# Layer norm statistics of chunks 4 to 7 and the angles' rounding moved to ScalarE, the norm's offset to GpSimd

### Which function is being tuned?

```python
xn = (x - mean(x, -1)) / sqrt(var(x, -1) + 1e-5)
ctrl = xn @ W_ctrl + b_ctrl           # ug, ang, cand, q, k, v, a, be, og
# q, k, v: causal convolution of 4 taps, silu; q, k scaled to length 1
cos_a, sin_a = cos(ang), sin(ang)
for t in range(256):                  # the recurrence
    rot  = rotate(vec @ W_block, cos_a[t], sin_a[t])
    vec  = upd[t] * rot + (1 - upd[t]) * cand[t]
    S    = alpha[t] * S + beta[t] * outer(k[t], v[t] - S @ k[t])
    read = S @ q[t]
s = (concat(rms(read), rms(vec)) @ W_out + b_out) * sigmoid(og)
g = silu(ffn(xn))                     # gate, up, silu(gate) * up, down
out = x + s * g
```

### What does the change do?

`ln_moments` on ScalarE takes the place of the statistics and the square root for the chunks 4 to 7: four Copy activations that add up -x/128 for each row, four Square activations that add up (x - mean)^2, then the square root. VectorE keeps the reciprocal, now in slot 10. `ln_offset` makes the offset on GpSimd, between the rounding of the quantised x and that of h. The rounding of the angles to whole turns (adding and taking away 12582912) becomes two Identity activations on ScalarE for the chunks 3 to 7, right behind the copy of the angles out of PSUM. The period of chunk 0 stays as it was. The new functions, and what changes in the order:

```diff
+LN_ACT, ANG_ACT = 4, 3
...
+            def ln_offset(ch):
+                c, p = num(ch), ch[1]
+                pool.wait_ge(s["ln_rstd"], 2 * c + 1)
+                g.tensor_tensor(ln_sd[p][:, :, 2], ln_sum[p][:, :, 0], ln_sd[p][:, :, 1], MUL).then_inc(s["ln_rstd"], 1)
...
                     h_scaled(ch)
                     x_round(nxt)
+                    if has(c, 3):
+                        ln_offset(nxt3)
                     h_round(ch)
...
+            def ln_moments(ch):
+                c, p = num(ch), ch[1]
+                n = c - LN_ACT
+                act.wait_ge(x_in, 64 * c + 64)
+                act.wait_ge(s["ln_rstd"], 2 * c - 2)
+                act.wait_ge(s["qhp"], 4 * (c - 3))
+                scrap = HM[:, 0:512].rearrange("q (g d) -> q g d", g=NG)
+                for t in range(NG):
+                    a.activation(scrap[:, t, :], X[:, t, :], ACT.Copy, scale=-1.0 / D, accum_out=ln_sum[p][:, t, 0:1])\
+                        .then_inc(s["ln_mean"], 1)
+                act.wait_ge(s["ln_mean"], NG * n + NG)
+                for t in range(NG):
+                    a.activation(scrap[:, t, :], X[:, t, :], ACT.Square, bias=ln_sum[p][:, t, 0:1], scale=1.0,
+                                 accum_out=ln_sum[p][:, t, 1:2]).then_inc(s["ln_var"], 1)
+                act.wait_ge(s["ln_var"], NG * n + NG)
+                a.activation(ln_sd[p][:, :, 0], ln_sum[p][:, :, 1], ACT.Sqrt, bias=eps[:, 0:1], scale=1.0 / D).then_inc(s["ln_std"], 1)
+
+            def angle_round(ch):
+                c = num(ch)
+                act.wait_ge(s["pj_evac"], 8 * c + 4)
+                a.activation(YN[:, :], YA[:, :], ACT.Identity, bias=eps[:, 4:5], scale=1.0).then_inc(s["n_high"], 1)
+                act.wait_ge(s["n_high"], c - ANG_ACT + 1)
+                a.activation(YN[:, :], YN[:, :], ACT.Identity, bias=eps[:, 5:6], scale=1.0).then_inc(s["n_ready"], 1)
...
                         evac_qkv(nxt2, 1)
                         evac_ang(nxt2)
+                        angle_round(nxt2)
                     silu_gate(ch, 3)
...
                         vec_sqrt(prv2)
                     if has(c, 3):
-                        ln_sqrt(nxt3)
+                        ln_moments(nxt3)
                     reads_sqrt(prv)
...
                 v.reciprocal(ln_sd[p][:, :, 1], ln_sd[p][:, :, 0]).then_inc(s["ln_rstd"], 1)
+                if c >= LN_ACT:
+                    return
                 dve.wait_ge(s["ln_rstd"], 2 * c + 1)
                 v.scalar_tensor_tensor(ln_sd[p][:, :, 2], ln_mv[p][:, :, 0], -1.0, ln_sd[p][:, :, 1], MUL, MUL)\
...
-                elif m == 6 and has(c, 2):
-                    angle_round(nxt2)
                 elif m == 8:
                     h_scale(ch)
-                elif m == 9 and has(c, 3):
-                    ln_stats(nxt3)
-                    dve.wait_ge(s["ln_stats"], NG * num(nxt3) + NG)
-                    ln_aggregate(nxt3)
-                elif m == 10 and has(c, -2):
-                    vec_inv(prv2)
-                elif m == 11 and has(c, 3):
-                    ln_inverse(nxt3)
+                elif m == 10:
+                    if has(c, -2):
+                        vec_inv(prv2)
+                    if has(c, 3):
+                        ln_inverse(nxt3)
```

More of the change, by code:

```diff
@@ L54, in build @@
         ones_col = sb("ones_col", [128, 1])
-        eps = sb("eps", [128, 4])
+        eps = sb("eps", [128, 6])
         w_all = sb("w_all", [128, 928])
@@ L93, in build @@
         ln_sd = [sb(f"ln_sd{p}", [128, NG, 3]) for p in range(2)]
+        ln_sum = [sb(f"ln_sum{p}", [128, NG, 2]) for p in range(2)]
         XH, XM = sb("XH", [128, 512]), sb("XM", [128, 512])
@@ L158, in build @@
         zqk_st, zv_st, z_st = sem("qk_stored"), sem("v_stored"), sem("rest_stored")
-        names = ("ln_stats ln_aggr ln_std ln_rstd xn_ready pj_done pj_evac f_evac n_ready f_ready sc_ready "
+        names = ("ln_mean ln_var n_high ln_stats ln_aggr ln_std ln_rstd xn_ready pj_done pj_evac f_evac n_ready f_ready sc_ready "
                  "rc_done sq_ready ss_ready st_ready ri_ready prepb cq_ready reads_early rotated prod pred delta outer decay state gs "
@@ L671, in before @@
                 g.memset(eps[:, 2:3], 1e-6)
+                g.memset(eps[:, 4:5], ROUND_INT)
+                g.memset(eps[:, 5:6], -ROUND_INT)
                 g.memset(eps[:, 3:4], BINADE_0).then_inc(cst, 1)
@@ L693, in body @@
             def body(ch, c):
-                nxt, nxt2, prv, prv2 = move(ch, 1), move(ch, 2), move(ch, -1), move(ch, -2)
+                nxt, nxt2, nxt3, prv, prv2 = move(ch, 1), move(ch, 2), move(ch, 3), move(ch, -1), move(ch, -2)
                 if c == 0:
```

### What does the profiler show before the change?

The page is one execution under the profiler, slowest core; times in us unless marked ns, Lnnn a source line. Parts: engine busy times, 40 slices in busy tenths (PEclk is TensorE's granted clock), DMA queues, the critical chain, the costliest instruction groups (busy, mean ns, idle before and its releaser), DMA issues.

```text
span 531.1 us, 6001 instructions
## 1 busy us (share of the span) xinstructions
PE 378.3 (71%) x1311; PEld 226.6 (43%) x1311; DVE 463.9 (87%) x1756; ACT 229.8 (43%) x420; POOL 362.6 (68%) x284
## 2 busy tenths in 40 slices
PE   6969659458683797578867885789868385585625
PEld 2333244135233453435363643554555163264514
DVE  4846678935999999999999999999999999999972
ACT  2354653456236534555345434653364225133321
POOL 2350065639968975799658976888698959923951
PEclk9998869868986799769965898579858655566665
DMA  4154328102640545037411752064405410301233
GB/s 128 39 95 71 68 59 184 23 4 65 157 81 1 128 119 106 14 86 183 99 20 34 165 141 49 0 151 129 89 0 133 116 20 0 99 1 21 60 79 79
DMA packets 152106, 41.14 MB, mean 77 GB/s; under 512 B 135236, under 2 KB 150020, under 8 KB 152071
## 3 DMA queue, kind: packets, MB, share of 16 engines
q1 hardware_dynamic: 149326, 39.92, 32.9%
q10 hardware_dynamic: 2744, 0.85, 0.9%
HBM read 21.36 MB, written 18.09 MB: 74 GB/s over the span
## 4 chain that ended last, share of the span: by engine, by line
DVE 57%; PE 14%; POOL 12%; ACT 7%; issue 6%; DMA 2%; SPq 1%; ACTq 1%; DVEq 0%; POOLq 0%
DVE MP L1315 7%; DVE R L1206 6%; DVE S L1337 6%; DVE D_B L1320 6%; DVE D_B L1327 5%; DVE VP L1278 4%; DVE D_B L1285 3%; POOL PQ L566 3%; PE PJ L1547 3%; DVE S L1345 3%; DVE D_B L1139 2%; PE PJ L1559 2%; DVE ln_sd L1132 2%; DVE HID L1166 2%; PE GATE_B L1585 1%
## 5 line engine op out<-in xcount | busy, mean ns | idle before, releaser
L1547 PE MATMUL PJ<-XC,w_tap 128*128 128x512 f32 x192 | 92.6, 629 | 4.5 <-ACT XC L804 4.1
L566 POOL TENSOR_TENSOR PQ<-S,Q 128x2048 f32<-128x2048 f32 (+4 forms) x25 | 73.4, 2969 | 3.5 <-DVE S L1345 3.4
L1547 PEld LDWEIGHTS PJ<-XC,w_tap 128*128 128x128 f32 x192 | 38.3, 202 | 50.2 <-issue 43.6
L1337 DVE SCALAR_TENSOR_TENSOR S<-S,GA,D_B 128x64 f32<-128x64 f32 x256 | 59.2, 273 | 0.0
L1278 DVE TENSOR_TENSOR VP<-LB,D_B 128x48 f32<-128x48 f32 x256 | 57.9, 226 | 0.0
L1315 DVE TENSOR_TENSOR MP<-S,K_B 128x256 f32<-128x256 f32 x128 | 53.6, 419 | 4.1
L1327 DVE TENSOR_TENSOR D_B<-K_B,DT 128x256 f32<-128x256 f32 x128 | 54.0, 422 | 1.0
L1320 DVE TENSOR_REDUCE D_B<-MP 128x32 f32<-128x256 f32 x128 | 53.5, 418 | 0.0
L1285 DVE TENSOR_REDUCE D_B<-VP 128x16 f32<-128x48 f32 x256 | 51.7, 202 | 0.0
L1559 PE MATMUL PJ<-YA,w_rot 128*128 128x512 f32 x32 | 27.7, 1018 | 31.2 <-ACT RET L860 29.6
L1614 PE MATMUL UP_B<-w_gu,XQT 128*128 128x352 f32 x64 | 29.8, 552 | 26.5 <-DVE HID L1166 23.5
(11 more groups left out here) (217 smaller groups left out, 930.0 us busy)
## 6 DMA issues: line engine op xcount, KB each, us to landing
z_scratch<-ZR SPq DMA_DIRECT2D x7, 768.0 KB, 4.2
LB<-z_scratch SPq DMA_DIRECT2D x7, 768.0 KB, 5.3
OC<-reads_scratch SPq DMA_DIRECT2D x16, 256.0 KB, 3.0
qk_scratch<-ZQ SPq DMA_DIRECT2D x7, 512.0 KB, 3.3
LB<-qk_scratch SPq DMA_DIRECT2D x7, 512.0 KB, 4.1
v_scratch<-ZV SPq DMA_DIRECT2D x8, 256.0 KB, 3.1
LB<-v_scratch SPq DMA_DIRECT2D x8, 256.0 KB, 3.4
reads_scratch<-VH SPq DMA_DIRECT2D x8, 256.0 KB, 2.6
```

Source lines behind the costliest of these rows:

```text
L566: g.tensor_tensor(PQ[x][:, m0:m1, :, 0:HD].rearrange("q m (h j) i -> q (m h) j i", j=HD), S[:, slot:slot + n].rearrange("q m h j i -> q (m ...
L1337: ins = v.scalar_tensor_tensor(S[:, new, hl].rearrange("q j i -> q (j i)"), S[:, slot, hl].rearrange("q j i -> q (j i)"), GA[p][:, hl, m:m ...
L1547: ins = mm(o, w_tap[:, TAP_OF[u], j, :], XC[:, :, j:j + CT], start=(j == 0), stop=(j == TAPS - 1))
```

### How fast was the old version?

| what | value |
|---|---|
| median of 3 runs | 532.57 us (531.17 to 533.19) |
| the profiled execution: its time, its span | 532.92 us, 531.1 us |
| busy: DVE, PE, POOL, ACT | 463.9, 378.3, 362.6, 229.8 us |
| share of DVE in the chain that ended last | 57% |
| DVE idle for a wait from 150 to 430 us | 0.6 us, once |
| L1132, the norm's offset on DVE | x8, 11.0 us busy; min 165, median 1378, max 2603 ns |
| L1187, the rounding of the angles on DVE | x8, 3.4 us busy, mean 431 ns |

### Faster or slower?

New time over old: 0.9755, so faster.

The changed kernel takes 520.17 us (median of 4 runs, 517.2 to 522.59) where the kernel before took 532.8 us: the ratio is 0.9755, with a 95% interval of 0.972 to 0.979. The profiled execution took 520.09 us and its span is 518.3 us.

What follows compares the result with a forecast made beforehand. VectorE was taken to set the middle periods: 15.0 us saved on the norm plus 1.9 us on the angles' rounding, 16.9 us, less 5.6 us of waits leaves 11.3 us; 532.6 - 11.3 = 521.3 us, between 516.0 and 527.0.

Steps and rivals of the forecast that it cites:

- main step: VectorE, chunks 1 to 4: the norm's 128x4 offset, 2.59 us, read as held up by GpSimd and counted in full.
- The rest of VectorE's share: VectorE beside the offset: statistics and aggregation 1.2 us in each of four periods, angles' rounding 1.9 us over five.
- The statistics: VectorE, chunks 1 to 4: statistics and their aggregation leave its path, 1.2 us a period after some 0.1 us of overlap.
- the rounding of the angles: VectorE's path in five periods: 0.43 us each, about 0.37 us without the overlap, 1.9 us in all.
- The step that failed: VectorE waits for the chain behind a period's first SiLU: 1.4 us taken off in each of four periods, 5.6 us.
- the slack: From the end of a period's first SiLU (239.62) to VectorE's use of it (241.49): 1.87 us.
- what the chain itself gained: Work behind ScalarE's new activations may come up to 1 us earlier.
- The new activations: ScalarE ahead of the norm's square root: eight activations, 3.3 us, with waits some 4 us, fitting in its 5.07 us idle gap.
- The strongest way: ScalarE's adding-up activations over 1.3 us each, squares and h's offset over 5.6 us late, VectorE waits: about 536 us; slower 0.03.

### Why was the prediction right in its time and wrong in two of its steps?

The prediction said 521.3 us (516.0 to 527.0), and the kernel took 520.17. Its main step held. That the time came within 1.2 us is in part luck: it took off 5.6 us for waits of which little came, and this was offset by a share of VectorE's work that it put some 1 us too high, and by a start 2.1 us later that it did not have.

**The main cause, right.** The change is faster mainly because it takes the norm's offset off VectorE, where it stood still behind GpSimd. The prediction took VectorE as the engine that sets the middle periods and read the norm's 128x4 offset, 2.59 us long, as held up by GpSimd, so that its removal counts in full. With the offset (and its reciprocal) put back on VectorE in the old slot the changed kernel took 529.19 us, so it carries 9.0 us of the gain of 12.6. With all work left on VectorE, and the mean only read from PSUM and not from SBUF, the instruction took 0.16 us beside the same GpSimd work and the kernel before fell to 524.25 us. In a slot where GpSimd runs shorter instructions it took 0.31 us and ended 0.02 us from the end of one of them. Where GpSimd was idle it took 0.17 us with both inputs in SBUF. So it was held by having two inputs in SBUF while GpSimd worked there. The Trainium skill, "SBUF — State Buffer", section "Who interferes with whom", says that a VectorE instruction with two SBUF inputs contends with a GpSimd instruction that reads SBUF, because its second input comes through the read interface that the two share. By the section "Summary: rules for kernel authors" of the same page of the Trainium skill the second of them to issue is blocked until the first has finished. The runs agree: 2.57 us beside a GpSimd instruction of 3.16 us, 0.31 us beside one of 1.28 us.

**The rest of VectorE's share, a little too high.** The statistics were counted as 1.2 us and the rounding of the angles as 0.37 us in each period. With the offset, of whose 2.59 us the sum holds 2.55, that made 4.12 us. The periods 1, 2 and 4, which had no wait, gained 3.85 us. The difference is the empty slots. The outer product (L1327 before, L1366 after) needs the delta (L1324, L1363) of its slot. Before, slots 9 and 11:

```profile
272.13 0.19 DVE L1324 TENSOR_TENSOR DT<-LB,D_B 128x32 f32<-128x32 f32 x1
...
273.43 0.41 DVE L1327 TENSOR_TENSOR D_B<-K_B,DT 128x256 f32<-128x256 f32 x1
...
278.10 0.19 DVE L1324 TENSOR_TENSOR DT<-LB,D_B 128x32 f32<-128x32 f32 x1
278.21 0.17 DVE L1130 RECIPROCAL ln_sd<-ln_sd 128x4 f32<-128x4 f32 x1
...
280.93 0.42 DVE L1327 TENSOR_TENSOR D_B<-K_B,DT 128x256 f32<-128x256 f32 x1
```

From delta to outer product slot 9 took 1.30 us, slot 11 took 2.83 us and slot 6, with the rounding, 0.47 us. Each takes 0.22 us when it is empty (266.56 to 266.78 in the changed kernel), while independent work starts 0.11 us after the delta. Slot 10, which now holds the reciprocal, went from 0.22 to 0.26 us. That is 1.08 + 2.61 + 0.25 - 0.04 = 3.90 us, against the 3.85 us gained. With the angles' rounding put back the periods without a wait grew by 0.2 us, not by 0.37. For the same reason, and because VectorE waited for other engines in places, that part of the change can't be seen in the total (521.33 us with it undone, 520.17 without). The statistics were not put back alone; their 1.08 us is read from the slot.

**The step that failed: the waits.** The prediction took off 1.4 us in each of four periods, 5.6 us, for VectorE waiting on the chain that starts at slot 8 and runs over GpSimd, ScalarE and TensorE. In the changed kernel VectorE waited 1.2 us between 150 and 410 us (0.3 us for a first SiLU of a period, 0.9 us for GpSimd's products of the reads), where it had waited 0.6 us between 150 and 430. Two sizes were off.

The first is the slack, the time from the end of a period's first SiLU to its use. The prediction read it in one period, and that one has the smallest of four:

| start of period | 2 | 3 | 4 | 5 |
|---|---|---|---|---|
| slack before, us | 3.30 | 1.87 | 3.09 | 2.39 |
| slack after, us | 1.80 | none, waits 0.29 | 2.38 | 0.64 |

So the slack did shrink, as the prediction had it, by 0.7 to 2.2 us in each, but only in period 3 was it used up.

The second is what the chain itself gained, at most 1 us by the prediction. The reason it gained more lay in a row that the prediction used for something else: ScalarE idled 5.07 us for the statistics, and squares, the offset of h and the scaling of the reads stood behind that wait. The new activations took 3.0 us where 4 were allowed, and the square root came 6.2 us after the second load of keys and not 8.4 (265.84 - 259.62 against 273.55 - 265.18). So the chain gained 2.2 us at its head, where the squares and the offset of h start, and 4.2 us at ScalarE's copy of the transposed x (273.97 - 259.62 against 283.73 - 265.18). With one wait added that puts the square root back to where it was, the kernel took 528.28 us and VectorE waited 7.1 us, 3.0 us of it for the first SiLU and 3.9 us for GpSimd's products of the reads, which the prediction had not named. A ScalarE that still waits for VectorE would thus have cost waits of the size predicted, or more, and the change had removed just that wait.

**What was not foreseen: the transfers.** The change adds 72 bytes a partition ahead of large tiles. The same packets then took 190.2 us of the DMA engines' time and not 174.7, and chunk 1 started at 116.8 and not 114.8 us. With the old tiles at their old addresses and nothing else changed the packets took 174.8 us again, chunk 1 started at 113.8 us and the kernel took 516.42 us, near the lower end of the range. So the packets' time comes from where the two small tiles stand. Of the 3.8 us between the two medians some 3 us, ahead of chunk 1, go with the slower transfers; the rest lies in two waits and is not tied to them. The Trainium skill, "DMA: Bandwidth & Descriptors", section "How a descriptor splits into AXI transactions", says that a descriptor that doesn't start at a multiple of 256 bytes has its first transaction start at the boundary below and pays for the unused bytes. By that rule moving a tile can change what its transfers cost, and 15 us more of packet time were measured; but whether the old addresses were such multiples is not on record, so that this is the mechanism is not shown. Which of the two shifts (8 bytes at one tile, 64 at another) does it, and on which transfers, was not tried.

**Slower after all?** The strongest way named was adding-up activations of over 1.3 us each, with the work behind them late. They followed each other every 0.30 us for the mean and 0.39 us for the squares.

### What carries over to other kernels?

A tiny instruction with a duration of microseconds can be a wait in disguise, as it was here: look at what ends when it ends, and ask where its inputs lie, since reading one 128x4 input from PSUM, with a 0.16 us copy to put it there, took 8 us off the kernel before. When work is moved off the limiting engine, look at which other engine stood in line behind that work: an in-order queue that no longer waits brings everything behind it forward, and here this kept 8 us of the saving (520.17 us against 528.28 with the queue held back). Read the slack in every period, not in one. When new tiles move the large ones that DMA reads and writes, try them behind those as well (516.42 us here against 520.17), and compare the DMA queue's share times the span before and after.

### What did the runs show of the hardware that was not expected?

- Moving the tiles by 8 to 72 bytes a partition, at the same packets and bytes, raised the time of the packets from 174.3 to 174.8 us (three kernels) to between 189.1 and 190.3 us (five kernels).
- An instruction on VectorE that needs the result of the one before it starts 0.22 us after the start of a 128x32 subtraction, where an independent one starts after 0.11 us.
- A 128x128 activation that adds up its row, with the read of the sum behind it, takes 0.30 us of ScalarE's time (Copy) or 0.39 us (Square with a bias from SBUF); the scaling of x with scale and bias from SBUF takes 0.41 us (1.65 us for four).
